# Sparse cross-attention: weighted values summed through a PSUM bank, norms' arithmetic on another engine, first and last tiles reordered

### Which function is being tuned?

```python
q = split(rmsnorm(x_tokens, gamma_q) @ Wq.T)
kn = rmsnorm(ctx, gamma_kv)
k = split(kn @ Wk.T)
v = split(kn @ Wv.T)
mask = (jnp.abs(ctx_pos - ctx_index_per_token[:, :, None]) <= 1)[:, None]
scores = jnp.einsum('bhqd,bhkd->bhqk', q, k) / math.sqrt(hd)
w = jnp.square(jax.nn.relu(scores))
w = jnp.where(mask, w, 0.0)
denom = jnp.maximum(w.sum(-1, keepdims=True), EPS_DEN)
out = jnp.einsum('bhqk,bhkd->bhqd', w / denom, v)
out = out.transpose(0, 2, 1, 3).reshape(B, T, D)
return x_tokens + out @ Wo.T
```

### What does the change do?

The values' product is made in two instructions: the first of the three rows goes into a PSUM bank (the second transpose bank of before, so the transposes now have one bank), the other two stay in `near`. The sum over three rows, one strided reduction before, is two additions, the first inside the PSUM bank and the second into `o`. The sums of weights lie in PSUM instead of SBUF. The arithmetic of the context's root mean squares goes from VectorE to GpSimd, except the reciprocal. Wo is loaded later and its low part is made on GpSimd, in steps 1 and 2. In the first lists the loads, the table's writes, the small products and the copies are put in another order; for the last tiles the low part of tile 63 and the residuals of tiles 62 and 63 are VectorE's, read straight from PSUM, one copy is left out, and TensorE projects tile 61 ahead of the transpose of tile 62.

```diff
-        Q_BANK, TURN_BANK, Y_BANK, KV_BANK, SMALL_BANK = 0, 2, 4, 6, 7
+        Q_BANK, TURN_BANK, SUM_BANK, Y_BANK, KV_BANK, SMALL_BANK = 0, 2, 3, 4, 6, 7
...
         def multiply_values(dve, n):
             dve.wait_ge(weight_ready, n + 1)
+            if n:
+                dve.wait_ge(o_ready, n)
             v = values_near(n).rearrange("p j (h i) -> p j h i", i=HD)
-            nc.vector.tensor_tensor(v, v, by_row(weights(n)).unsqueeze(3).broadcast_to([P, NEAR, NH, HD]), ALU.mult)\
-                .then_inc(share_ready, 1)
+            w = by_row(weights(n)).unsqueeze(3)
+            nc.vector.tensor_tensor(ps[:, SUM_BANK].rearrange("p (h i) -> p h i", i=HD), v[:, 0],
+                                    w[:, 0].broadcast_to([P, NH, HD]), ALU.mult).then_inc(share_ready, 1)
+            nc.vector.tensor_tensor(v[:, 1:NEAR], v[:, 1:NEAR], w[:, 1:NEAR].broadcast_to([P, NEAR - 1, NH, HD]),
+                                    ALU.mult).then_inc(share_ready, 1)
 
         def sum_values(dve, n):
-            dve.wait_ge(share_ready, n + 1)
+            v = values_near(n)
+            dve.wait_ge(share_ready, 2 * n + 2)
+            nc.vector.tensor_tensor(ps[:, SUM_BANK], ps[:, SUM_BANK], v[:, 1], ALU.add).then_inc(sum_ready, 1)
+            dve.wait_ge(sum_ready, n + 1)
             if n >= 2:
                 dve.wait_ge(turn_done, n - 1)
-            nc.vector.tensor_reduce(o[:, n % 2], values_near(n).rearrange("p j f -> p f j"), axis=AX.X, op=ALU.add)\
-                .then_inc(o_ready, 1)
+            nc.vector.tensor_tensor(o[:, n % 2], ps[:, SUM_BANK], v[:, 2], ALU.add).then_inc(o_ready, 1)
...
+        def last_output_low(dve):
+
+            n = NT - 1
+            dve.wait_ge(o_hi_ready, NT)
+            nc.vector.tensor_tensor(o_lo[:, n % 2], ps[:, TURN_BANK].rearrange("p (c k) -> p c k", c=C),
+                                    o_hi[:, n % 2].bitcast(F32), ALU.subtract).then_inc(o_lo_last, 1)
+
+        def last_residual(dve, n):
+            dve.wait_ge(y_done, n + 1)
+            dve.wait_ge(x_sum_ready, n + 1)
+            nc.vector.tensor_tensor(x_rows[:, n % NN], ps[:, Y_BANK + n % 2], x_rows[:, n % NN], ALU.add)\
+                .then_inc(last_out_ready, 1)
...
             for n in range(NX):
                 load_x(sp, n)
             write_table(sp, 0)
-            for c in range(C):
-                load_weight(sp, 3, c)
+            load_ctx(sp, 2)
+            for b in range(2, 4):
+                load_c_rows(sp, b)
             load_x_rows(sp, 0)
             load_x_rows(sp, 1)
             write_table(sp, 1)
             load_x(sp, 3)
-            for b in range(2, 4):
-                load_c_rows(sp, b)
-                load_ctx(sp, b)
+            load_ctx(sp, 3)
+            sp.wait_ge(near_loaded[0], 16)
+            for c in range(C):
+                load_weight(sp, 3, c)
+            load_c_rows(sp, 4)
...
         def pe_turn(pe, n):
             pe.wait_ge(o_ready, n + 1)
-            if n >= 2:
-                pe.wait_ge(turned_ready, n - 1)
-            elif n == 1:
-                pe.wait_ge(edge_ready, 2)
+            if n:
+                pe.wait_ge(turned_ready, n)
...
+            if n == NT + 1:
+                pe_result(pe, n - 4)
             if 3 <= n < NT + 3:
                 pe_turn(pe, n - 3)
-            if n >= 4:
+            if n >= 4 and n != NT + 1:
                 pe_result(pe, n - 4)
...
+        def rms_scale(pool, pair):
+            cols, at = slice(2 * pair, 2 * pair + 2), pair_columns(pair)
+            pool.wait_ge(inverse_ready, pair + 1)
+            nc.gpsimd.tensor_tensor(rms_t[:, at], rms_r[:, at], rms_r[:, at], ALU.mult).then_inc(rms_step, 1)
+            pool.wait_ge(rms_step, 4 * pair + 1)
+            nc.gpsimd.tensor_tensor(rms_t[:, at], rms_t[:, at], rms_a[:, at], ALU.mult).then_inc(rms_step, 1)
+            pool.wait_ge(rms_step, 4 * pair + 2)
+            nc.gpsimd.tensor_scalar(rms_t[:, at], rms_t[:, at], -0.5, 1.5, ALU.mult, ALU.add).then_inc(rms_step, 1)
+            pool.wait_ge(rms_step, 4 * pair + 3)
+            nc.gpsimd.tensor_tensor(rstd[:, cols], rms_t[:, at], rms_r[:, at], ALU.mult).then_inc(rms_step, 1)
+
+        def output_weight_low(pool, c):
+            pool.wait_ge(whi_ready, 4 * 3 + c + 1)
+            nc.gpsimd.tensor_tensor(w_lo[:, WO, c], stage[:, 1, c], w_hi[:, WO, c].bitcast(F32), ALU.subtract)\
+                .then_inc(wo_low_ready, 1)
```

More of the change, by code:

```diff
@@ L147, in xattn_program @@
             "q_done turn_done y_done k_done v_done edge_done")
-        product_ready, score_ready, den_ready, den_bound, inv_ready, weight_ready, share_ready, o_ready = one(
-            "product_ready score_ready den_ready den_bound inv_ready weight_ready share_ready o_ready")
-        rms_step, last_step, c128_lo_ready, ident_ready, nought_ready = one("rms_step last_step c128_lo_ready ident_ready nought_ready")
+        product_ready, score_ready, den_ready, den_bound, inv_ready, weight_ready, share_ready, sum_ready, o_ready = one(
+            "product_ready score_ready den_ready den_bound inv_ready weight_ready share_ready sum_ready o_ready")
+        inverse_ready, o_lo_last, last_out_ready = one("inverse_ready o_lo_last last_out_ready")
+        last_step, c128_lo_ready, ident_ready, nought_ready = one("last_step c128_lo_ready ident_ready nought_ready")
         x_hi_ready, x_sum_ready, turned_ready, o_hi_ready, y_ready = one(
@@ L158, in xattn_program @@
         positive_ready, weight_raw = one("positive_ready weight_raw")
+        mean_ready, rms_step, wo_low_ready = one("mean_ready rms_step wo_low_ready")
         x_lo_ready, o_lo_ready, out_ready, guard_ready, c_lo_ready, steps_ready = one(
@@ L208, in project_rows @@
             return last
[L214 removed]
+        Q_BANK, TURN_BANK, SUM_BANK, Y_BANK, KV_BANK, SMALL_BANK = 0, 2, 3, 4, 6, 7
         FIRST_BANK = {("k", 0): KV_BANK, ("v", 0): Y_BANK + 1, ("k", 1): TURN_BANK, ("v", 1): Q_BANK + 1}
[L216 removed]
+        EDGE_BANK = (Y_BANK, SUM_BANK)
         AHEAD = 2
@@ L229, in inverse, with total, pair_columns @@
             return ps[:, SMALL_BANK, NH * (n % 2):NH * (n % 2) + NH]
+        def total(n):
+            return ps[:, SMALL_BANK, 2 * NH + NH * (n % 2):2 * NH + NH * (n % 2) + NH]
         def weights(n):
-            at = 2 * NH + NEAR * NH * (n % 2)
+            at = 4 * NH + NEAR * NH * (n % 2)
             return ps[:, SMALL_BANK, at:at + NEAR * NH]
+        def pair_columns(pair):
+            return slice(2 * (pair % 2), 2 * (pair % 2) + 2)
         def load_x(sp, n):
@@ L244, in load_x_rows @@
                 sp.wait_ge(stored[n % NN], 16 * (n // NN))
+            elif n >= C:
+                sp.wait_ge(wo_low_ready, n - C + 1)
             else:
@@ L270, in write_table @@
                 .then_inc(table_written[b], 16)
+            if b == 0:
+                sp.wait_ge(nought_ready, 1)
+            sp.dma_start(tables[b][0:1], edge[32:33].rearrange("p a d -> p (a d)")).then_inc(table_written[b], 16)
+            if b == 0:
+                sp.wait_ge(edge_ready, 2)
+            sp.dma_start(tables[b][P + 1:P + 2], edge[b:b + 1].rearrange("p a d -> p (a d)"))\
+                .then_inc(table_written[b], 16)
         def store_output(sp, n):
-            sp.wait_ge(out_ready, n + 1)
+            if n < NT - 2:
+                sp.wait_ge(out_ready, n + 1)
+            else:
+                sp.wait_ge(last_out_ready, n - NT + 3)
             sp.dma_start(out_dram[n // T, :, n % T], x_rows[:, n % NN]).then_inc(stored[n % NN], 16)
@@ L313, in narrow_sync @@
                     write_table(sp, b + 1)
-                if t == 0 and b + 4 < B:
-                    load_c_rows(sp, b + 4)
+                if t == 2 and b + 5 < B:
+                    load_c_rows(sp, b + 5)
                 if t == 2 and b + 4 < B:
@@ L364, in pe_turn @@
                 cols = slice(c * P, (c + 1) * P)
-                last = nc.tensor.transpose(ps[:, TURN_BANK + n % 2, cols], o[:, n % 2, cols], ident[:])
+                last = nc.tensor.transpose(ps[:, TURN_BANK, cols], o[:, n % 2, cols], ident[:])
             last.then_inc(turn_done, 1)
         def pe_result(pe, n):
-            pe.wait_ge(o_lo_ready, n + 1)
+            if n == NT - 1:
+                pe.wait_ge(o_lo_last, 1)
+            else:
+                pe.wait_ge(o_lo_ready, n + 1)
             if n >= 2:
@@ L375, in pe_result @@
                 pe.wait_ge(edge_ready, 1)
-                pe.wait_ge(wlo_ready, 16)
+                pe.wait_ge(wo_low_ready, C)
             project_rows(ps[:, Y_BANK + n % 2], WO, o_hi[:, n % 2], o_lo[:, n % 2]).then_inc(y_done, 1)
@@ L408, in narrow_pe @@
                 pe_values(pe, 0, FIRST_BANK["v", 0], range(c, c + 1))
-            pe_edge(pe, 1)
+            for k in range(2):
+                pe_edge(pe, k)
             pe_keys(pe, 1, FIRST_BANK["k", 1])
@@ L435, in sum_weights @@
             dve.wait_ge(weight_raw, n + 1)
```

(109 more changed lines are left out.)

24 lines of the change are left out of this document (removed).

### What did one profiled run look like?

How to read it: one execution, slowest core, us unless ns; L and a number is a source line. 1 busy time by engine, 2 the same in 40 slices (tenths; PEclk the granted TensorE clock), 3 DMA queues, 4 the chain that set the end, 5 groups by cost and what they waited for, 6 DMA issues and landing times.

```text
span 582.4 us, 7263 instructions
## 1 busy us (share of the span) xinstructions
PE 517.2 (89%) x2236; PEld 400.8 (69%) x2236; DVE 528.6 (91%) x583; ACT 266.6 (46%) x624; POOL 340.3 (58%) x344
## 2 busy tenths in 40 slices
PE   7937899989998999899998999899998999888674
PEld 6725687677776777677776777678776877655453
DVE  6309999999999999999999999999999999999990
ACT  6722544364445444364445444354544444344322
POOL 1403457556765667566765667566765666666433
PEclk9975899999999999999999999989998999999978
DMA  7697878978998999979998899979988898987601
GB/s 262 224 396 258 285 284 296 347 289 302 363 310 303 326 335 328 336 285 309 360 312 304 324 335 327 340 284 320 364 302 277 309 323 315 321 306 277 240 20 75
DMA packets 46826, 172.99 MB, mean 297 GB/s; under 512 B 5632, under 2 KB 5632, under 8 KB 38592
## 3 DMA queue, kind: packets, MB, share of 16 engines
q0 software_dynamic: 9216, 100.67, 51.3%
q1 hardware_dynamic: 37568, 71.82, 32.8%
HBM read 147.17 MB, written 25.30 MB: 296 GB/s over the span
## 4 chain that ended last, share of the span: by engine, by line
DVE 51%; issue 35%; DMA 5%; POOL 2%; ACT 2%; SPq 2%; PE 2%; DVEq 0%; POOLq 0%
DVE o L465 19%; DVE near L422 18%; DVE ps L447 3%; DVE ps L451 2%; DVE near L458 2%; DVE den L436 2%; DMA c_in<-ct 2%; DMA near<-table,token_idx 2%; DVE den L442 2%; PE ps L206 1%; DVE rms_t L481 1%; DMA c_rows<-cN 1%; SPq L168 1%; POOL stage L719 1%; DMA stage<-woT 1%
## 5 line engine op out<-in xcount | busy, mean ns | idle before, releaser
L701 POOL DMA_INDIRECT near<-table,token_idx x64 | 62.8, 981 | 147.5 <-DVE o L465 146.1
L206 PE MATMUL ps<-w_hi,x_hi 128*128 128x512 f32 x256 | 108.3, 423 | 33.4 <-DVE near L422 29.9
L465 DVE TENSOR_REDUCE o<-near 128x512 f32<-128x1536 f32 x64 | 122.7, 1918 | 0.0
L458 DVE TENSOR_TENSOR near<-near,ps 128x1536 f32<-128x1536 f32 x64 | 112.2, 1753 | 2.2
L430 DVE TENSOR_REDUCE score<-near 128x48 f32<-128x1536 f32 x64 | 112.2, 1753 | 2.2
L422 DVE TENSOR_TENSOR near<-near,ps 128x1536 f32<-128x1536 f32 x64 | 111.8, 1747 | 0.0
L206 PE MATMUL ps<-w_hi,o_hi 128*128 128x512 f32 x264 | 111.7, 423 | 0.0
L206 PE MATMUL ps<-w_lo,o_hi 128*128 128x512 f32 x264 | 105.7, 400 | 0.0
L206 PE MATMUL ps<-w_hi,o_lo 128*128 128x512 f32 x264 | 105.2, 398 | 0.0
L206 PE MATMUL ps<-w_hi,x_lo 128*128 128x512 f32 x256 | 104.6, 409 | 0.0
L206 PE MATMUL ps<-w_lo,x_hi 128*128 128x512 f32 x256 | 104.6, 408 | 0.0
(11 more groups left out here) (67 smaller groups left out, 668.3 us busy)
## 6 DMA issues: line engine op xcount, KB each, us to landing
x_in<-xt SPq DMA_DIRECT2D x64, 256.0 KB, 6.7
stage<-xN SPq DMA_DIRECT2D x64, 256.0 KB, 6.4
out<-stage SPq DMA_DIRECT2D x64, 256.0 KB, 5.8
table<-kv SPq DMA_DIRECT2D x16, 512.0 KB
c_in<-ct SPq DMA_DIRECT2D x16, 256.0 KB, 5.6
c_rows<-cN SPq DMA_DIRECT2D x16, 256.0 KB, 6.8
stage<-wkT SPq DMA_DIRECT2D x4, 256.0 KB, 5.1
stage<-wvT SPq DMA_DIRECT2D x4, 256.0 KB, 6.1
```

Source lines behind the costliest of these rows:

```text
L206: last = nc.tensor.matmul(out, rows[part_r][:, c], w_part[part_w][:, w, c], start=c == 0 and n == 0, stop=c == C - 1 and n == len(TERMS) - 1)
L458: nc.vector.tensor_tensor(v, v, by_row(weights(n)).unsqueeze(3).broadcast_to([P, NEAR, NH, HD]), ALU.mult)\
L465: nc.vector.tensor_reduce(o[:, n % 2], values_near(n).rearrange("p j f -> p f j"), axis=AX.X, op=ALU.add)\
L701: nc.gpsimd.indirect_dma_start(near[:, n % NG], None, tables[b], bass.IndirectOffsetOnAxis(ap=token_idx[:, n:n + 1].bitcast(U32), axis=0))\
```

### What were the times without the change?

| | |
|---|---|
| median of three runs | 583.52 us |
| profiled execution's own time | 584.2 us |
| its span | 582.4 us |
| TensorE matmul busy | 517.2 us (89%) |
| VectorE busy | 528.6 us (91%) |
| ScalarE busy | 266.6 us (46%) |
| GpSimd busy | 340.3 us (58%) |
| mean DMA rate | 297 GB/s, 172.99 MB in all |
| mean granted TensorE clock | 0.961 of full speed |

### What was expected?

VectorE set the steady pace before; afterwards TensorE and DMA together would, at about 7.65 us a tile. Steady stretch, start and tail: 583.5 - 29 - 10 - 4 = 540.5 us; predicted 541 us, range 531 to 556.

### What happened to the run time?

Run time went down by 6.8%.

The kernel after takes 544.12 us (median of four runs, 540.48 to 546.00) against 583.6 us before (583.27 to 583.98): a ratio of 0.9316, 95% interval 0.9267 to 0.9365. The profiled execution of after is its fastest, 540.48 us with a span of 538.7 us.

A forecast was written before the change was run, and what follows sets the result against it.

The forecast's parts named there:

- What VectorE would save: Steady tiles: about 0.45 us less for the values and 0.2 us for the norms, leaving VectorE 7.45 to 7.5 us a tile.
- The sums of weights in PSUM: Steady tiles: placing these sums in PSUM changes next to nothing.
- the step that failed: Steady tiles: pace passes from VectorE to TensorE and DMA together, about 7.65 us; 0.48 us saved on 60 tiles, 29 us.
- The start: Before tile 0: VectorE's 23.05 us wait for context rows behind output weights shrinks, needing only gathered rows and queries; about 10 us.
- The tail: After 560 us, a stretch of 22.40 us: fewer copies and an earlier second-last projection save about 4 us.
- The ways to a slower kernel: Additions through one PSUM bank, transposes' single bank and norms on GpSimd cost time or stall TensorE: 590 us; slower 0.03.
- The strongest one: Dependent additions through one PSUM bank cost nearly 1 us each, and TensorE stalls as well: 590 us; slower 0.03.
- The shortfall held more likely: Steady tiles: transfers, already 0.92 busy, stretch as the pace rises, and the period stays near 7.85 us; no separate chance given.

### Why was the prediction right in its sum and wrong in who sets the pace?

**The main cause.** VectorE set the pace before, and summing the three weighted rows by two contiguous additions instead of one strided reduction shortened its bare step (the step of a tile with nothing waited for) from 7.87 to 7.45 us. With the old product and reduction put back alone, the kernel took 563.4 us instead of 544.1 us: 19 of the 39.5 us. With the norms' arithmetic of twelve of the sixteen sequences back on VectorE alone it took 554.0 us: another 10 us. The rest, about 10 us if the parts add up, is left for the first and last tiles; in the two profiled executions, which differ by 43.7 us in span, tile 2 starts 9.0 us earlier, and from the start of the last tile to the end it is 4.4 us less. The forecast added up to 43 us saved, near those 43.7 us, but the profiled execution of the new kernel is the fastest of its four, and the medians differ by 39.5 us.

**What VectorE would save.** Forecast: 0.45 us a tile for the values and 0.2 us for the norms, for a need of 7.45 to 7.5 us. Right in size: the passes over 512 elements took 0.69 us each, that over 1024 took 1.21 us, the bare step is 7.45 us. The forecast's own terms (3.18 us for the four new passes, 3.68 us for the two old ones) leave 0.50 us ahead of any overlap, and not 0.45 us; it took the short passes at 0.66 us, a little too low, and the measured saving is 0.42 us. The norms were 0.24 us a tile (8.11 less 7.87 us). With each undone alone the mean step rose from 7.63 to 7.94 and to 7.82 us, so 0.31 and 0.19 us of the two reached the time. The sums of weights in PSUM changed next to nothing, as forecast: the four small operations on them took 918 ns together before and 915 ns after.

**Who sets the pace afterwards: the step that failed.** Forecast: "the pace passes to TensorE and DMA together, at about 7.65 us". The step came out as 7.63 us, but VectorE still sets it. Its 7.45 us plus 0.15 us of waits for late gathers make 7.60 us. Where no gather was late, in the kernel after, TensorE kept up with 7.45 us:

```profile
400.00:460.00 60.00, 59.90 (x274) 47.50 (x273) 58.59 (x84) 29.88 (x71) 41.79 (x45) 1.00 0.95 337
```

274 matmuls at 34 a tile are 8.06 tiles in 60 us. TensorE's need was read as 7.64 us from its busy time before (61.12 us for eight tiles), which overstates it, as a gap in the trace of before shows:

```profile
206.00 0.39 PE L206 MATMUL ps<-w_lo,o_hi 128*128 128x512 f32 x1
206.23 0.40 PE L206 MATMUL ps<-w_hi,o_lo 128*128 128x512 f32 x1
206.82 0.48 PE L206 MATMUL ps<-w_hi,x_hi 128*128 128x512 f32 x1 [0.20 <-POOL x_lo L684]
```

Matmuls that follow at once start 0.23 us apart, but each record lasts 0.40 us. So the matmul of 206.82 us came 0.36 us late and only 0.20 us of it count as idle; eleven such gaps would make up the difference (an estimate from these rows). When an addition was left out of VectorE's step, TensorE was busy 100.00 of 100.00 us and needed 7.42 us a tile, and the kernel took 521.3 us. Had TensorE held after's pace at 7.65 us, that kernel would have gained nothing in the steady stretch. The transfers do take part: with a tenth of the traffic left out the kernel took 535.1 us and the step 7.50 us. It was luck that the wrong limit gave a right sum: it lay 0.02 us from the measured pace.

**The start.** Forecast: 10 us, because VectorE would no longer wait for context rows that queue behind output weights, and tile 0 would need only its gathered rows and queries. Tile 0 started 15.8 us earlier and tile 2 9.0 us earlier. With the loads in their old order alone, tile 0 still started at 35.55 us, so most of its advance is VectorE's list, which no longer works off the norms of the second pair and the low part of Wo first. The late context rows then held up GpSimd, and tile 2 started 6.2 us later than in the kernel after. So the queue of the loads counts for tile 2 and the shorter list for tile 0. Why tile 2 still waits 5.3 us is in GpSimd's timeline of the kernel after:

```profile
39.16 1.29 POOL L712 TENSOR_TENSOR x_lo<-x_in,x_hi 128x512 fp32r<-128x512 f32 x1 [8.11 <-ACT x_hi L576]
40.60 0.97 POOL L729 DMA_INDIRECT near<-table,token_idx  x1
```

The gather of tile 2 stands behind the low part of tile 3's tokens in GpSimd's list, and GpSimd idles 8.11 us for them; their load took 10.75 us while the transfers were saturated (385 GB/s from 30 to 60 us). With the tokens of tile 3 and later not loaded, GpSimd issued that gather at 32.55 us and tile 2 started at 45.35 us without a wait. But tiles 3 and 4 then waited, and tile 4 started at 65.71 us, where it started at 64.45 us in the kernel after.

**The tail.** Forecast: 4 us, from fewer copies and an earlier second-last projection; from the start of tile 63 to the end 28.7 us became 24.3 us. Part of that is TensorE's granted clock, which the forecast left out. In the chain that ended last, 12 matmuls and then 12 more before the change:

```profile
560.34 4.79 PE ps L206 x12
...
565.57 2.81 PE ps L206 x12
```

and 12 and then 24 after it:

```profile
520.06 2.81 PE ps L207 x12
...
528.98 5.88 PE ps L207 x24
```

Before, the granted clock was 0.50 (1.2 GHz) from 559.7 to 564.0 us; it had begun to fall in the 6 us ahead of that (mean 0.78), in which TensorE was busy 2.19 us. The first 12 matmuls took 2.0 us longer than the second 12, which ran at 1.00 (2.4 GHz). In the kernel after it was 1.00 in all of these. That is no sure gain: with the early loads in their old order, and the last tiles those of after, the last 24 matmuls took 7.31 us at a mean of 0.78, and the tail 27.1 us. In the four runs whose values' product, additions and last tiles are those of the kernel after, the tail took 24.7 to 27.1 us. So less than the 4.4 us is due to the copies and the order of projections; how much was not tried.

**The ways to a slower kernel.** The strongest one had dependent additions through one bank at nearly 1 us each. They took 0.69 us, with 0.04 us between the end of the first and the start of the second. The single bank for transposes cost TensorE nothing visible: no wait of the kind is among the waits of the steady stretch. The shortfall held more likely, transfers that stretch until the period is 7.85 us, came in small: the transfers rose from 0.92 to 0.97 busy and the gathers from 8.0 to 9.3 us, for waits of 0.15 us a tile.

### What carries over to other kernels?

Before forecasting that the pace passes to the next engine, take that engine's need from the distance between the starts of its back-to-back instructions, not from its busy time divided by the tiles: the busy time of a TensorE that waits now and then overstates it (7.64 against 7.42 us here). A reduction over three strided rows is worth trying as additions of contiguous rows, since it took 1.92 us, and the two additions, with a product split to suit, 0.42 us less in all. Once the limits stand this close (VectorE 7.45 us a tile, TensorE 7.42 us, the transfers 7.4 us by 0.97 busy of 7.63 us), a saving on one of them reaches the time only in part: 0.42 us of VectorE's work came to 0.31 us a tile. And a gain of a few us in the last tiles is not to be trusted from one execution: the same last 24 matmuls took 5.88 us or 7.31 us by the clock that was granted.

### What did the runs show of the hardware?

- Operations of VectorE with two SBUF inputs waited until the GpSimd operation under way had ended: on two elements per partition 1.22 us beside GpSimd's 1.29 us, and 0.16 us when GpSimd was idle (at 45.16 us in the kernel before). The same on 512 elements: 0.68 us alone, up to 1.61 us beside GpSimd; with one input in PSUM the same addition stayed at 0.69 us in every tile.
- On VectorE, reading the input three rows at a time across a stride took 1.92 us for 1536 elements, 0.17 us more than the reduction of the scores, contiguous and of the same size (1.75 us). The two additions hold VectorE for 1.34 us together (from 206.37 us to 207.71 us, where the next operation starts), the strided reduction held it for 1.85 us (200.61 to 202.46 us). So the stride would be about a third of the 0.51 us between them; this is worked out, as no run reduced the values without the stride.
- With one row of the values left out, TensorE was busy 100.00 of 100.00 us with 458 matmuls, while the transfers were 0.98 busy at 353 GB/s.
- The four runs of the kernel after spread over 5.5 us, those of the kernel before over 0.7 us. The kernel after depends on when gathers land, and that may be the reason; it was not tried.
